# Accumulators closed, copied out and opened one by one; last stores by quarters; first scores in two other banks

**Profiler page.** One profiled execution on the slowest core, in us unless ns is written; L12 is line 12 of the kernel. 1 busy time (PEld: TensorE's weight loads), 2 busy tenths in 40 slices (PEclk: granted clock), 3 DMA queues, 4 the chain that ended last, 5 costly groups with the idle time before them and its releaser, 6 DMA issues.

```text
span 1132.9 us, 19847 instructions
## 1 busy us (share of the span) xinstructions
PE 1083.2 (96%) x6997; PEld 673.4 (59%) x6997; DVE 888.8 (78%) x989; ACT 684.8 (60%) x719; POOL 374.6 (33%) x188
## 2 busy tenths in 40 slices
PE   7789789999999999989999999999999999999988
PEld 2245355646556555456666666666666666666677
DVE  6869598887974328898788888888888888889870
ACT  6977577887785443375465465465465466466373
POOL 0011022330321110054345345345345345344474
PEclk9889999999999999999999999999999999999999
DMA  9412424244231121210012002002002002002010
GB/s 333 163 60 90 149 75 167 94 148 168 78 109 38 57 93 47 84 38 19 25 32 75 20 30 80 19 28 83 19 28 83 19 28 83 19 28 65 1 38 19
DMA packets 66650, 80.14 MB, mean 71 GB/s; under 512 B 4016, under 2 KB 50480, under 8 KB 66608
## 3 DMA queue, kind: packets, MB, share of 16 engines
q1 hardware_dynamic: 26816, 50.74, 13.2%
q10 hardware_dynamic: 39792, 28.84, 7.8%
HBM read 66.98 MB, written 12.58 MB: 70 GB/s over the span
## 4 chain that ended last, share of the span: by engine, by line
issue 66%; POOL 23%; PE 5%; ACT 3%; DVE 2%; POOLq 1%; DMA 0%; DVEq 0%; ACTq 0%
POOL region L394 18%; POOL region L382 3%; POOL region L379 2%; PE ps L1438 1%; PE ps L1440 1%; PE ps L1439 1%; ACT region L888 1%; ACT v_lo L872 1%; PE ps L1210 1%; PE ps L1215 0%; DVE region L423 0%; PE ps L1213 0%; DVE region L490 0%; ACT region L877 0%; POOLq L393 0%
## 5 line engine op out<-in xcount | busy, mean ns | idle before, releaser
L394 POOL TENSOR_TENSOR region<-region 128x1024 f16<-128x1024 f32 x128 | 294.6, 2302 | 399.7 <-ACT region L1170 399.6
L1169 ACT ACTIVATE region<-region 128x1024 f16 (+1 forms) x128 | 135.2, 1056 | 289.9 <-DVE region L779 280.2
L1438 PE MATMUL ps<-v_hi,region 128*128 (+1 forms) x1024 | 280.8, 274 | 4.4 <-ACT region L1182 4.4
L1440 PE MATMUL ps<-v_hi,region 128*128 (+1 forms) x1024 | 280.3, 274 | 0.0
L1439 PE MATMUL ps<-v_lo,region 128*128 (+1 forms) x1024 | 279.6, 273 | 0.0
L1423 PE MATMUL ps<-region,kT_hi 128*128 (+1 forms) x1024 | 262.8, 379 | 6.4 <-DVE region L744 4.2
L1275 PE MATMUL ps<-region 128*128 128x512 fp8e4 (+4 forms) x1216 | 232.7, 351 | 10.8 <-DVE region L490 8.5
L744 DVE SCALAR_TENSOR_TENSOR region<-region,ps 128x512 f32 (+2 forms) x256 | 168.6, 681 | 55.7 <-PE ps L1423 52.3
L757 DVE TENSOR_TENSOR region<-region 128x1024 f32<-128x1024 f32 x112 | 179.0, 1598 | 18.7 <-DVE region L744 13.4
L1275 PEld LDWEIGHTS ps<-region 128*128 128x128 f16 x1216 | 111.5, 99 | 122.6 <-DVE region L490 9.9
L1423 PEld LDWEIGHTS ps<-region,kT_hi 128*128 (+1 forms) x1024 | 99.9, 98 | 108.5 <-issue 9.0
(11 more groups left out here) (118 smaller groups left out, 1031.2 us busy)
## 6 DMA issues: line engine op xcount, KB each, us to landing
region<-in_adj_cols SPq DMA_DIRECT2D x64, 256.0 KB, 4.7
region<-in_adj ACTq DMA_DIRECT2D x64, 256.0 KB, 2.6
region<-in_adj SPq DMA_DIRECT2D x28, 512.0 KB, 3.3
x_scratch<-region ACTq DMA_DIRECT2D x8, 512.0 KB, 2.8
q_scratch<-region ACTq DMA_DIRECT2D x8, 512.0 KB, 3.7
region<-q_scratch SPq DMA_DIRECT2D x8, 512.0 KB, 4.2
region<-x_scratch SPq DMA_DIRECT2D x8, 512.0 KB, 3.3
out<-region SPq DMA_DIRECT2D x8, 512.0 KB, 3.0
```

The source lines that it names most:

```text
L394: nc.gpsimd.tensor_tensor(p_lo[:, slot], p_f[:, slot % 2], p_hi[:, slot], ALU.subtract).then_inc(p_ready, 1)
L1169: nc.scalar.activation(p_hi[:, slot], place, ACT.Exp)
L1438: nc.tensor.matmul(acc[:, e, 0:D + 1], hi, v_hi[:, tile, 0:D + 1], start=first, stop=False)
L1440: last = nc.tensor.matmul(acc[:, e, 0:D + 1], lo, v_hi[:, tile, 0:D + 1], start=False, stop=final)
```

**Timings so far.**

| | us |
|---|---|
| time, median of 3 runs | 1135.36 |
| time of the profiled execution | 1134.69 |
| its span | 1132.9 |
| TensorE matmul busy | 1083.2 (96%) |
| VectorE busy | 888.8 (78%) |
| ScalarE busy | 684.8 (60%) |
| GpSimd busy | 374.6 (33%) |
| up projection of the last block (24 matmuls) begins | 418.28 |
| last matmul begins, lasts | 1127.11, 0.27 |

**Computes.**

```python
h = jnp.maximum(_layernorm(x), 0.0)
x = x + _L0_gnn_ref(h, adj, ...)      # sum of 16 picked neighbours / 16, two dense layers
h = jnp.maximum(_layernorm(x), 0.0)
q, k, v = h @ Wq.T, h @ Wk.T, h @ Wv.T
scores = jnp.where(adj.T, q @ k.T, NEG)
attn = jnp.where(adj.T, softmax(scores, axis=1), 0.0)
out = x + attn @ v                    # N = 4096 rows, D = 256
```

**Modification.** In the step that closes or opens a query block's sums, the matmuls go column group by column group instead of tile by tile; a new semaphore tells ScalarE of each group that is closed. ScalarE copies each bank with its sum of probabilities (257 columns) by itself, and TensorE opens each bank when that bank's copy is done. After the last block VectorE inverts, normalizes and releases one group after the other, and each has its own store of 128 KB. The first two score tiles of query block 0 go to banks 2 and 3, which the last aggregation does not use, and no longer wait for `hid_lo`.

```diff
-        out_sb = carve([E, D], F32, 4)
+        out_sb = carve([E, D + 1], F32, 4)
-        den_raw = carve([E], F32, 4)
+        column_done = sem("column_done")
+        def score_bank(i, g, u):
+            if i is 0 and g > 0:
+                return (2 * g + u) % 4
+            return 2 + u if i is 0 else u
...
-            store_out(NB - 1)
-            sp.wait_ge(out_stored, 16 * NB)
+            for e in range(E):
+                sp.wait_ge(out_ready, NB + e)
+                sp.dma_start(out_v[NB - 1, :, e, :], out_sb[:, e, 0:D]).then_inc(out_stored, 16)
+            sp.wait_ge(out_stored, 16 * (NB - 1 + E))
...
-                        dve.wait_ge(drained, i - 1)
-                        invert(den_raw)
+                        dve.wait_ge(drained, (i - 1) * E)
+                        invert(out_sb[:, :, D])
...
-            dve.wait_ge(pv_done, NB * STEPS)
-            invert(acc[:, :, D])
             dve.wait_ge(x1_loaded, 16 * NB)
-            order.wait()
             for e in range(E):
-                done = normalize(e, acc)
-            done.then_inc(out_ready, 1)
+                if e < E - 1:
+                    dve.wait_ge(column_done, (NB - 1) * (E - 1) + e + 1)
+                else:
+                    dve.wait_ge(pv_done, NB * STEPS)
+                invert(acc[:, e, D:D + 1], e, e + 1)
+                order.wait()
+                normalize(e, acc).then_inc(out_ready, 1)
...
             def drain(i):
-                act.wait_ge(pv_done, (i + 1) * STEPS)
                 act.wait_ge(x1_loaded, 16 * (i + 1))
-                nc.scalar.copy(out_sb, acc[:, :, 0:D])
-                nc.scalar.copy(den_raw, acc[:, :, D]).then_inc(drained, 1)
+                for e in range(E):
+                    if e < E - 1:
+                        act.wait_ge(column_done, i * (E - 1) + e + 1)
+                    else:
+                        act.wait_ge(pv_done, (i + 1) * STEPS)
+                    nc.scalar.copy(out_sb[:, e, :], acc[:, e, 0:D + 1]).then_inc(drained, 1)
...
-                    bank = tile % 4 if i is 0 else u
+                    bank = score_bank(i, g, u)
...
-                    elif tile == 0:
-                        pe.wait_ge(hid_lo, NB)
+                    elif tile >= 2:
+                        pe.wait_ge(copied, tile - 1)
...
-            def attend(m, g, slot):
+            def attend(m, g, slot, emptied=None):
                 pe.wait_ge(p_ready, m + 1)
-                for u in range(2):
-                    tile = 2 * g + u
-                    first = g is 0 and u == 0
-                    final = g is STEPS - 1 and u == 1
-                    for e in range(E):
+                opens, closes = g is 0, g is STEPS - 1
+                by_column = [(u, e) for e in range(E) for u in range(2)]
+                by_tile = [(u, e) for u in range(2) for e in range(E)]
+                for u, e in by_column if opens or closes else by_tile:
+                        tile = 2 * g + u
+                        first = opens and u == 0
+                        final = closes and u == 1
+                        if first and emptied is not None:
+                            pe.wait_ge(drained, emptied + e + 1)
...
+                        if final and e < E - 1:
+                            last.then_inc(column_done, 1)
                 last.then_inc(pv_done, 1)
...
-                if last_acc:
-                    pe.wait_ge(drained, i - 1)
-                else:
+                if not last_acc:
                     pe.wait_ge(v_lo_s, NB)
-                attend(base + 3, 0, 0)
+                attend(base + 3, 0, 0, (i - 2) * E if last_acc else None)
```

More of the change, by code:

```diff
@@ L319, in store_out @@
                 sp.wait_ge(out_ready, i + 1)
-                sp.dma_start(out_v[i], out_sb).then_inc(out_stored, 16)
+                sp.dma_start(out_v[i], out_sb[:, :, 0:D]).then_inc(out_stored, 16)
             for b in range(1, NB):
@@ L742, in add_mask @@
                     dve.wait_ge(qk_done, 2 * n + u + 1)
-                    bank = (2 * g + u) % 4 if i is 0 else u
+                    bank = score_bank(i, g, u)
                     nc.vector.scalar_tensor_tensor(
@@ L780, in shift, with invert @@
                                         ALU.subtract).then_inc(shifted, 1)
-            def invert(sums):
-                order.mark(nc.vector.tensor_scalar(den, sums, 1e-30, None, ALU.max))
+            def invert(sums, e0=0, e1=E):
+                order.mark(nc.vector.tensor_scalar(den[:, e0:e1], sums, 1e-30, None, ALU.max))
                 order.wait()
-                order.mark(nc.vector.reciprocal(rden, den))
+                order.mark(nc.vector.reciprocal(rden[:, e0:e1], den[:, e0:e1]))
             def normalize(e, values):
-                return nc.vector.scalar_tensor_tensor(out_sb[:, e, :], values[:, e, 0:D], rden[:, e:e + 1],
+                return nc.vector.scalar_tensor_tensor(out_sb[:, e, 0:D], values[:, e, 0:D], rden[:, e:e + 1],
                                                       x1_in[:, e, :], ALU.mult, ALU.add)
```

**Outcome.** The edit hardly moved the run time (-0.23%).

The changed kernel takes 1132.92 us (median of 20 runs, 1130.41 to 1134.94) against 1135.05 us for the kernel before (20 runs). The ratio is 0.9977 with a 95% interval of 0.9969 to 0.9985: 2.6 us saved, between 1.7 and 3.5 us; the two medians by themselves lie 2.1 us apart. The profiled execution took 1132.64 us with a span of 1130.9 us, 2.0 us less than before.

The account below looks back on a forecast made before the run. TensorE sets the pace, standing still only at seams between query blocks, before the first scores and after the last matmul. The terms sum to 3.5 us saved, or 5.1 us with the clock; forecast 1131.4 us, between 1129.0 and 1134.0.

Parts of the forecast that it names:

- a gain of over 0.2%: The whole kernel gets faster by over 0.2%: chance 0.74, against 0.20 for within 0.2% and 0.06 for slower.
- The end: After the last matmul VectorE ends 0.7 us sooner normalizing by quarters; the last store, with fewer bytes, saves 0.7 us.
- The first scores: Start of query block 0: scores skip a 1.97 us wait, but the up projection awaits VectorE's subtraction; gain 0.4 us.
- The last seam: In the last block ScalarE's copy starts no earlier, but its first part is shorter; TensorE starts 0.7 us sooner.
- The half-speed matmuls after that pause: About 15 matmuls behind the last block's pause return to a 0.11 us pitch from 0.21 us; 1.6 us, even odds.
- The five small waits at the seams inside the loop: TensorE's five waits on the copy-out between query blocks inside the loop vanish; 1.0 us saved together.
- The strongest way to the other side: Four copies per block delay ScalarE's exponentials, half a microsecond per seam, and four stores queue: 1137.5 us; chance slower 0.06.

**Why the prediction was right about the time, and wrong in one step.**

The forecast was 1131.4 us, between 1129.0 and 1134.0 us; measured were 1132.92 us. Its sum was 3.5 us saved, or 5.1 us if matmuls behind the last seam kept full speed; taken from 1135.36 us these give 1131.9 and 1130.3 us, with the forecast between them. The main cause of the gain is the end of the kernel. Of 2.6 us saved (ratio 0.9977, 0.9969 to 0.9985), the work behind the last matmul gives 2.0 us: 3.8 instead of 5.8 us from the start of the last matmul to the end. Shown on the chip: the kernel before with the new end alone took 1132.94 us, ratio 0.9982, and the same 3.8 us; the changed kernel with the old end put back took 1133.88 us, ratio 0.9988 (0.9977 to 1.0000), and needed 5.8 us again. The forecast called a gain of over 0.2% likely; the interval, 0.15 to 0.31%, leaves open whether it is one.

- *The end, forecast as 1.4 us, 0.7 us each for VectorE and the last store.* Right in mechanism, low in size. VectorE's last normalization ends 1.61 us after the last matmul starts, against 2.44 us, 0.83 us less. With one store put back for four, the end took 5.0 us, so quartering the store is worth 1.2 us. This was the mis-sized term: the last store takes 2.15 us from its issue to the end of the span with 128 KB and 3.4 us with 512 KB. The Trainium skill, page "DMA: Bandwidth & Descriptors", section "Anatomy of one DMA — SWDGE (gpsimd) path", gives about 2.0 us fixed plus bytes over 436 GB/s for a DMA that GpSimd issues, by estimate 2.3 and 3.2 us. The stores here are issued by SyncE, so the fit is not for them; in the traces they take 1.7 and 3.0 us (medians) from issue to landing, so the larger one costs 1.3 us more where the estimate has 0.9 us.
- *The first scores, forecast as 0.4 us because the up projection behind them waits for a subtraction on VectorE.* Right: the wait of 1.97 us ahead of the scores became one of 1.70 us ahead of the up projection, and from the start of the subtraction to the up projection 0.32 us were won.
- *The last seam, forecast as 0.7 us because ScalarE is late there with its copy of the sums and only the first copy gets shorter.* Right: TensorE's pause fell from 3.37 to 2.76 us, 0.61 us. That ScalarE's order sets this pause is shown: with the copy moved ahead of the third pair of exponentials in the last block alone, the pause fell from 2.76 to 0.31 us and the kernel took 1127.67 us, ratio 0.9926 to the kernel before.
- *The half-speed matmuls after that pause, even odds to go, worth 1.6 us.* In the profiled execution they stayed: the pause of 2.76 us was followed by a granted clock of 0.50, the lower of the two levels (1.2 GHz against 2.4 GHz), as the one of 3.37 us was before. With the pause at 0.31 us the clock stayed at 1.00. The length of a pause alone doesn't decide: behind another one, of 3.3 us and the same in both kernels, the clock stayed at 1.00 in both profiles.
- *The five small waits at the seams inside the loop, forecast as 1.0 us.* This step failed. "The five small waits should vanish, 1.0 us": they did vanish, and nothing came back. A loop block takes 85.63 us against 85.62 us before. TensorE's late start of 0.36 us at the seam is gone, and about 29 us behind it scores start late by 0.36 us more, because they wait for VectorE's copies (0.68 instead of 0.32 us). VectorE's work behind the seam, not the seam, sets the block's period. This is shown by leaving out three of its four normalizations there: the period of the kernel before falls to 85.27 us with the seam's wait still there, that of the changed kernel to 84.92 us with no wait left, and the 0.35 us between them is the seam's gain that VectorE had swallowed.

The strongest way to the other side, four copies that hold ScalarE longer and stores that queue behind one another, did not come about. The next exponentials start 1.04 us after four copies begin, 0.95 us after the old pair did; and the four stores overlap, each issued 0.78 us behind the one before it and landing after 1.7 us.

The sum of 3.5 us thus lost 1.0 us in the loop and about 0.2 us at the first scores and the last seam, and got back 0.6 us at the end; what the traces leave is 2.9 us, inside the measured interval. That the misses at the loop and the end went opposite ways is luck, and it brought the time nearer to the forecast.

**What to carry to other kernels.**

Here nothing ran beside the work behind the last matmul, so what was moved ahead of it or made shorter, 2.0 us, came off the time; look there first. A wait removed inside a loop brings nothing while another engine's work sets the loop's period: look for a second wait of the same engine later in the same turn, which here grew by the 0.36 us that were taken away. And where an engine's copy is late, see whether an instruction queued ahead of it is needed less urgently; moving it took 2.45 us off the pause here, making the first copy shorter 0.61 us.

**What the runs showed of the hardware.**

Copying four banks one by one costs ScalarE hardly more than copying them at once: four copies of 128x257 from PSUM took 1.18 us together, one of 128x1024 and one of 128x4 had taken 1.06 us. The stores of 128 KB did not wait for each other: the fourth was issued 2.35 us after the first (1128.75 − 1126.40), as each quarter was ready, while one takes 1.7 us to land, and the span ended 2.15 us after the last issue.

A pause of TensorE of 2.76 us at the last seam was followed by a granted clock of 0.50; a pause of 1.97 or 1.70 us at the first scores was not, nor one of 0.31 us. But the lengths don't order the outcomes. Early in the second layer scores wait 3.3 us for VectorE's copies in every run. In the kernel before:

```profile
487.78 1.04 PE L1423 MATMUL ps<-region,kT_hi 128*128 128x512 f16 x4 [3.28 <-DVE region L744]
```

Two stretches with what follows it (us of the span, busy us and instructions by engine, granted clock as a share of full speed, DMA): the kernel before, then the kernel before with the new end alone.

```profile
480.00:580.00 100.00, 96.49 (x645) 63.17 (x644) 85.41 (x83) 59.32 (x54) 45.87 (x20) 1.00 0.09 27
```

```profile
488.00:494.00 6.00, 5.18 (x21) 2.53 (x22) 5.25 (x7) 6.00 (x7) 4.44 (x3) 0.72 0.15 45
```

Behind this pause the granted clock stayed at 1.00 in five of the eight profiles, those of the kernel before and of the changed one among them, and fell to 0.50 in three: with the new end alone, with the copy moved ahead of the exponentials, and in the changed kernel with three normalizations left out. In these three the query block with that pause took 82.3, 82.0 and 83.4 us (between the transposes that begin it and the next) instead of 80.6 us. What decides between the two stays open, but one such drop costs 1.4 to 2.8 us, as much as the whole change gains.
